# Attention scores from 64-row tiles in alternating halves of the array

**Trace summary.** The page is one execution under the profiler, slowest core; times in us unless marked ns, Lnnn a source line. Parts: engine busy times, 40 slices in busy tenths (PEclk is TensorE's granted clock), DMA queues, the critical chain, the costliest instruction groups (busy, mean ns, idle before and its releaser), DMA issues. The chain is left out here.

```text
span 3669.4 us, 60922 instructions
## 1 busy us (share of the span) xinstructions
PE 3002.7 (82%) x19480; PEld 2149.4 (59%) x19480; DVE 2216.7 (60%) x5286; ACT 1842.6 (50%) x3454; POOL 1552.5 (42%) x1721
## 2 busy tenths in 40 slices
PE   5999999999966564399999319999999999996575
PEld 3666666666655454399999314555555555555464
DVE  4676766676744343444444547777777777774465
ACT  2555555555632231266666325666565565662144
POOL 5364545454436666388888520011011011013456
PEclk8999999999977777699999658999999999995588
DMA  4556565655425554488888972222222222213432
GB/s 108 108 120 108 120 108 119 108 120 108 91 92 173 170 174 163 125 143 144 142 145 145 234 218 46 67 66 60 68 63 58 72 63 56 68 42 132 142 98 87
DMA packets 297166, 410.23 MB, mean 112 GB/s; under 512 B 37534, under 2 KB 243871, under 8 KB 287648
## 3 DMA queue, kind: packets, MB, share of 16 engines
q1 hardware_dynamic: 238880, 317.43, 36.3%
q0 software_dynamic: 57984, 88.91, 12.1%
HBM read 214.31 MB, written 189.27 MB: 110 GB/s over the span
## 5 line engine op out<-in xcount | busy, mean ns | idle before, releaser
L467 ACT ACTIVATE l_probs<-l_ps_exp 128x512 f32<-128x512 f32 (+1 forms) x1792 | 958.7, 568 | 711.8 <-PE l_ps_exp L340 701.0
L317 PE MATMUL l_ps_max<-l_k_stack,l_q_stack 126*128 126x512 f32 (+3 forms) x2048 | 776.0, 409 | 66.4 <-DMA l_k_stack<-l_k_stacked 24.9
L641 DVE TENSOR_REDUCE l_row_max<-l_ps_max 128x1 f32<-128x512 f32 x1024 | 683.4, 686 | 239.1 <-PE l_ps_max L317 217.3
L340 PE MATMUL l_ps_exp<-l_q_stack,l_k_stack 128*128 128x512 f32 (+3 forms) x2048 | 733.0, 400 | 10.3 <-ACT l_probs L467 9.9
L317 PEld LDWEIGHTS l_ps_max<-l_k_stack,l_q_stack 126*128 126x128 f32 x2048 | 400.6, 197 | 366.5 <-DVE l_row_max L641 249.4
L364 PE MATMUL l_ps_o<-l_probs,l_v_ones 128*32 128x512 f32 (+3 forms) x4096 | 477.1, 539 | 19.2 <-POOL l_probs L690 9.9
L340 PEld LDWEIGHTS l_ps_exp<-l_q_stack,l_k_stack 128*128 128x128 f32 x2048 | 380.0, 196 | 186.1 <-ACT l_probs L467 95.1
L717 POOL TENSOR_TENSOR l_x_residual<-l_x_residual,l_b_out 128x1024 f32<-128x1024 f32 x32 | 76.1, 2379 | 758.3 <-DMA l_x_residual<-x 758.3
L1735 POOL DMA_INDIRECT e_sorted_rows<-e_x_rows,e_positions x256 | 268.6, 1049 | 166.3 <-issue 142.2
L690 POOL TENSOR_SCALAR_AFFINE_SELECT l_probs<-l_probs 128x384 f32<-128x384 f32 (+1 forms) x512 | 196.9, 410 | 317.6 <-ACT l_probs L467 317.4
L2050 POOL DMA_INDIRECT e_sum<-e_y_tile,e_x_tile x181 | 280.5, 1550 | 66.1 <-issue 50.4
(11 more groups left out here) (313 smaller groups left out, 7022.0 us busy)
## 6 DMA issues: line engine op xcount, KB each, us to landing
l_q_stack<-l_q_stacked SPq DMA_DIRECT2D x384, 128.0 KB, 4.5
e_x_tile<-e_sorted_rows SPq DMA_DIRECT2D x272, 138.0 KB
l_q_stacked<-l_q_parts SPq DMA_DIRECT2D x32, 1024.0 KB, 5.3
l_k_stack<-l_k_stacked SPq DMA_DIRECT2D x192, 128.0 KB, 6.1
l_x_to_turn<-x SPq DMA_DIRECT2D x32, 512.0 KB, 5.9
l_k_stacked<-l_k_parts SPq DMA_DIRECT2D x16, 1024.0 KB, 5.2
l_x_residual<-x SPq DMA_DIRECT2D x32, 512.0 KB, 5.7
x<-l_y_out SPq DMA_DIRECT2D x32, 512.0 KB, 4.6
```

The source lines that it names most:

```text
L317: mm = pe.matmul(m_ps[:, m_bank(part), col:col + w], qs[0:MAX_ROW, hm, qb * P:(qb + 1) * P], kr, start=True, stop=not causal)
L340: mm = pe.matmul(e_ps[:, e_bank(s, bk), col:col + w], kr, qs[:, s, q0:S], start=True, stop=True)
L467: act.activation(probs[:, g % 2, j, c * S:c * S + width[c]], e_ps[:, e_bank(s, c), 0:width[c]], ACT.Exp, scale=SCALE).then_inc(e_exped, 1)
L641: dve.tensor_reduce(col, m_ps[:, m_bank(part), :], AX.X, ALU.max).then_inc(m_reduced, 1)
```

**Starting point.**

- time, median of 3: 3654.15 us (3651.32 to 3655.94)
- profiled execution: 3671.12 us, span 3669.4 us
- busy: TensorE, its weight loads: 3002.7 us, 2149.4 us
- busy: VectorE, ScalarE, GpSimd: 2216.7, 1842.6, 1552.5 us
- maximum products (L317): busy, mean: 776.0 us, 409 ns, 2048 of them
- exponential products (L340): busy, mean: 733.0 us, 400 ns, 2048
- mask products (L320): busy, mean: 238.9 us, 233 ns, 1024

**Task.**

```python
# first attention layer (causal)
q, k = _rope(q, cos, sin), _rope(k, cos, sin)
scores = jnp.einsum('bhqd,bhkd->bhqk', q, k) * scale
scores = jnp.where(causal, scores, jnp.finfo(jnp.float32).min)
ex = jnp.exp(scores - jnp.max(scores, axis=-1, keepdims=True))
attn = ex / (jnp.sum(ex, axis=-1, keepdims=True) + 1e-08)
o = jnp.einsum('bhqk,bhkd->bhqd', attn, v)
out = jnp.einsum('bsi,oi->bso', o, w_out) + b_out
...
# second attention layer (one k and v for all heads, no mask)
q = hidden_state @ Wq + bq
k = hidden_state @ Wk + bk
v = hidden_state @ Wv + bv
scores = jnp.einsum('bhqd,bkd->bhqk', q, k) * scale
probs = jax.nn.softmax(scores, axis=-1)
out = jnp.einsum('bhqk,bkd->bhqd', probs, v)
```

**Change tried.** The score stacks are kept in the upper or lower 64 partitions, by the parity of the head, with the maxima's two rows at 62 and 63 of the half; the second layer's keys are written to both halves. Score products read 64 (or 62) rows. The transposes of x, of the maxima, of the raw outputs and of v are issued right after the value products. The causal mask and its identity become 32-bit. In the second layer v comes from the same product as k (rows 32 to 47 of its 48 columns) and is transposed. Loads of the stacks are regrouped: four transfers a stack and group of heads in place of three, four for the maxima in place of two. The order in `TURNS` stays.

```diff
-MAX_ROW = P - 2
+ROW_TILE = P // 2
+MAX_ROW = ROW_TILE - 2
...
+    VROW = 2 * HD
+    KV = VROW + HD
...
+    def rows_of(head, n):
+
+        return slice(head % 2 * ROW_TILE, head % 2 * ROW_TILE + n)
+
+    def max_at(head, qb):
+
+        group, j = divmod(head, GH)
+        return (group * GH + j % 2 * 2 + j // 2) * TB + qb
...
 
-        qs = sb("q_stack", [P, H, S], F32R)
-        ks = sb("k_stack", [P, H if causal else 2, S], F32R)
+        qs = sb("q_stack", [P, H // 2, S], F32R)
...
-                                kr = ks[0:MAX_ROW, hm, 0:w] if causal else ks[0:MAX_ROW, par if bm is b else 1 - par, :]
-                                mm = pe.matmul(m_ps[:, m_bank(part), col:col + w], qs[0:MAX_ROW, hm, qb * P:(qb + 1) * P],
+                                r = rows_of(hm, MAX_ROW)
+                                kr = ks[r, hm // 2, 0:w] if causal else ks[r, par if bm is b else 1 - par, :]
+                                mm = pe.matmul(m_ps[:, m_bank(part), col:col + w], qs[r, hm // 2, qb * P:(qb + 1) * P],
                                                kr, start=True, stop=not causal)
                                 if causal:
-                                    mm = pe.matmul(m_ps[:, m_bank(part), col + qb * P:col + w], ident16[:], mask[:],
+                                    mm = pe.matmul(m_ps[:, m_bank(part), col + qb * P:col + w], unit[:], mask[:],
                                                    start=False, stop=True)
                                 if last_of_part[qb]:
                                     mm.then_inc(m_scored, 1)
...
-                            kr = ks[:, s if causal else par, kb * P:(kb + 1) * P]
+                            r = rows_of(s, ROW_TILE)
+                            kr = ks[r, s // 2 if causal else par, kb * P:(kb + 1) * P]
                             w = (S - q0) if causal else S
-                            mm = pe.matmul(e_ps[:, e_bank(s, bk), col:col + w], kr, qs[:, s, q0:S], start=True, stop=True)
+                            mm = pe.matmul(e_ps[:, e_bank(s, bk), col:col + w], kr, qs[r, s // 2, q0:S], start=True, stop=True)
                             if bk not in done[i + 1:]:
                                 mm.then_inc(e_scored, 1)
...
+                        def turns():
+
+                            if not causal and s == V_AT[0] and exists(b + 1):
+                                pe.wait_ge(qk_evac, (b + 2) * NQ)
+                                ps = bank("x0", (v_evac, b + 2))
+                                for t in range(TB):
+                                    mm = pe.transpose(ps[:, t * HD:(t + 1) * HD], kf[VROW:VROW + HD, t * P:(t + 1) * P],
+                                                      ident[VROW:VROW + HD, VROW:VROW + HD])
+                                mm.then_inc(v_made, 1)
+
+                            if s in XT_AT and exists(b + 2):
+                                c = XT_AT.index(s)
+                                pe.wait_ge(xn_landed, (b + 3) * DMA)
+                                ps = bank("x0", (xt_split, (b + 2) * KC + c + 1))
+                                for t in range(TB):
+                                    mm = pe.transpose(ps[:, t * P:(t + 1) * P], xn[:, t, c * P:(c + 1) * P], ident[:])
+                                mm.then_inc(xt_turned, 1)
+
+                            if s % GH == MAX_AT:
+                                bt, gt = (b, g + 1) if g + 1 < GROUPS else (b + 1, 0)
+                                if exists(bt):
+                                    pe.wait_ge(m_reduced, (bt * H + gt * GH + GH) * NM)
+                                    ps = bank("x1", (mx_split, bt * GROUPS + gt + 1))
+                                    pe.transpose(ps[0:GH * TB, 0:P], mx[:, gt * GH * TB:(gt + 1) * GH * TB],
+                                                 ident[:]).then_inc(mx_turned, 1)
+
+                            if s % GH == 2:
+                                bt, gt = (b, g - 2) if g >= 2 else (b - 1, g + 2)
+                                if exists(bt):
+                                    G = bt * GROUPS + gt
+                                    pe.wait_ge(o_evac, G + 1)
+                                    ps = bank("x1", (o_normed, G + 1))
+                                    for t in range(TB):
+                                        mm = pe.transpose(ps[:, t * P:(t + 1) * P], osb[:, t * P:(t + 1) * P], ident[:])
+                                    mm.then_inc(o_turned, 1)
+
                         for step in TURNS:
                             if step == "sums":
                                 sums()
+                                turns()
                             elif step[0] == "max":
                                 row_scores(step[1])
...
                             i = V_AT.index(s)
...
-                            n = P if causal or i < 2 else HD
+                            n = P if causal or i < 2 else KV
                             for c in range(KC):
                                 mm = product(pe, ps[0:n, :], [w[:, c, i * P:i * P + n] for w in wqk],
                                              [x[:, c, :] for x in xt], c == 0, c == KC - 1)
...
                     pool.wait_ge(const_made, 2)
 
-                    pool.affine_select(out=mask[:], in_=mask[:], pattern=[[-1, P]], compare_op=ALU.is_ge,
+                    pool.affine_select(out=mask[:], in_=mask[:].bitcast(F32), pattern=[[-1, P]], compare_op=ALU.is_ge,
                                        fill=MASKED, base=0, channel_multiplier=1)
-                    pool.affine_select(out=ident16[:], in_=ident16[:], pattern=[[-1, P]], compare_op=ALU.is_equal,
+                    pool.affine_select(out=unit[:], in_=unit[:].bitcast(F32), pattern=[[-1, P]], compare_op=ALU.is_equal,
                                        fill=0.0, base=0, channel_multiplier=1)
...
                                 sp.wait_ge(mx_split, bt * GROUPS + gt + 1)
-                                for r in range(2):
-                                    sp.dma_start(qs[MAX_ROW + r:MAX_ROW + r + 1, gt * GH:(gt + 1) * GH, :].bitcast(F32),
-                                                 mh[:, r, :].bitcast(F32)).then_inc(max_landed, DMA)
+                                for half in range(2):
+                                    heads = GH // 2 * TB
+                                    for r in range(2):
+                                        row = half * ROW_TILE + MAX_ROW + r
+                                        sp.dma_start(qs[row:row + 1, gt * GH // 2:(gt + 1) * GH // 2, :].bitcast(F32),
+                                                     mh[half * heads:(half + 1) * heads, r, :].bitcast(F32)
+                                                     ).then_inc(max_landed, DMA)
...
-                                for n, r in enumerate((0, 1, 0)):
-                                    sp.dma_start(ks[n * HD:(n + 1) * HD, 1 - par, :].bitcast(F32),
-                                                 k_parts[:, r, :].bitcast(F32)).then_inc(ks_landed, DMA)
+                                for half in range(2):
+                                    for n, r in enumerate((0, 1, 0)):
+                                        row = half * ROW_TILE + n * HD
+                                        sp.dma_start(ks[row:row + HD, 1 - par, :].bitcast(F32),
+                                                     k_parts[:, r, :].bitcast(F32)).then_inc(ks_landed, DMA)
...
-                            hs = slice(gt * GH, (gt + 1) * GH)
-                            for n, (rq, rk) in enumerate(((0, 0), (0, 1), (1, 0))):
-                                for dram, stack, r in ((q_dram, qs, rq), (k_dram, ks, rk))[:2 if causal else 1]:
-                                    sp.dma_start(stack[n * HD:(n + 1) * HD, hs, :].bitcast(F32),
-                                                 dram[bass.ds(b + 1, 1), r, :, hs, :].rearrange("o d h t -> (o d) h t")
+                            to = slice(gt * GH // 2, (gt + 1) * GH // 2)
+                            for dram, stack, at_row, both_at in ((q_dram, qs, 0, HD), (k_dram, ks, 2 * HD, 0))[:2 if causal else 1]:
+                                for half in range(2):
+                                    row, heads = half * ROW_TILE, slice(gt * GH + half, (gt + 1) * GH, 2)
+                                    sp.dma_start(stack[row + both_at:row + both_at + 2 * HD, to, :].bitcast(F32),
+                                                 dram[b + 1, :, :, heads, :].rearrange("r d h t -> (r d) h t")
                                                  ).then_inc(stack_landed[gt], DMA)
+                                    sp.dma_start(stack[row + at_row:row + at_row + HD, to, :].bitcast(F32),
+                                                 dram[b + 1, 0, :, heads, :]).then_inc(stack_landed[gt], DMA)
...
-    a["l1_wqk"] = chunks(np.concatenate([f["L1_attn_Wq"][:, order], f["L1_attn_Wk"][:, one_head]], 1))
...
```

(3 more changed lines are left out.)

**Predicted.** TensorE was taken to set the pace where the change acts. About 260 us lost in the causal layer, less perhaps 110 us gained in the second, made net +150 us: 3800 us, range 3480 to 4000.

**Outcome.** The kernel now needs 22.0% more time.

The changed kernel takes 4460.16 us (median of 4, 4458.38 to 4464.7) against 3655.05 us, a ratio of 1.220 with a 95% interval of 1.2185 to 1.2216: 805 us slower. Nearly all of it lies in the causal layer. From the first to the last copy of a group's outputs (64 in each layer) that layer took 925 us before and 1667 us after, and its first copy came 30 us later; the second layer took 1051 us before and 1072 us after.

The account below looks back on a forecast made before the run.

Parts of the forecast that it names:

- the sum of +150 us: Whole kernel: net of about 260 us lost in the causal layer and perhaps 110 us gained in the second; slower 0.55.
- I put one change at 0.15 us ... about 260 us: Causal layer: four masks a head make eight shape changes, 1.2 us, less 0.2 us for a pair; 260 us over 256 heads.
- a pair of tiles: Causal layer: two neighbouring score tiles in opposite halves may run together, taking 0.2 us a head off.
- The mask's load also grows towards 197 ns, within that price.: Causal layer: the mask's weight load grows from 98 towards 197 ns, covered by the 0.15 us put on each shape change.
- A slot is 0.23 us ... five slots for eight tiles ... perhaps 110 us: Second attention layer: paired score tiles and dropped v products gain perhaps 110 us after VectorE's work and added changes around projections.
- score tiles that run in pairs: Second attention layer: eight tiles in about five slots of 0.23 us save 0.7 us a head, 177 us over 256 heads.
- small products that go: Second attention layer: 24 small v products, each behind a load of about 0.2 us, go: 4.8 us a batch, 76 us.

**Why the prediction was wrong.**

The main cause of the 805 us is that in the causal layer a half-height score tile and a full-height mask product take turns on TensorE, eight changes of the array's shape a head, around which nothing overlaps: neither the emptying nor the mask's load, which the same change made twice as long; and that TensorE was at the same time granted 0.63 to 0.66 of full speed in this layer where it had 1.00. The layer took 1667 us where it had taken 925 us. With each mask product made of two 64-row products in the half of its score tile, so that the shape stays, the changed kernel took 3817 us in place of 4460 us, although it did 1024 products more, and the clock in the layer came back to 0.89 to 0.91.

The forecast was slower, 3800 us in a range of 3480 to 4000 us. The direction was right, at odds of 0.55 to 0.42, and so was the emptying of the array as one mechanism; a second one, the lower clock, was missing. Of the 655 us by which the sum of +150 us fell short, some 130 us lie in the second attention layer and the rest in the causal one. Step by step:

- **"I put one change at 0.15 us ... about 260 us".** The term itself held: with nothing but half-height maximum products in the causal layer, eight changes a head, the kernel took 3927.76 us, 263 us more (0.13 us a change); with four changes a head 117 us more. That 260 and 263 agree so closely is in part luck: the forecast had taken 0.2 us a head off for a pair of tiles that this run does not have, and part of the 263 us is a lower clock (0.94 over the layer). In the changed kernel, at the full clock, the score part of a head (from its first maximum product to the exponential product of 384 columns) grew from 1.33 to 2.44 us, medians over the heads, 285 us over 256 heads, the 32-bit mask included. The Trainium skill, "TensorEngine Tiling (Array Packing)", Key Properties, says that changing the tiling mode drains the engine; the trace agrees, with 0.51 us for a first score tile and its mask where it was 0.19 us, medians again.
- **"The mask's load also grows towards 197 ns, within that price."** This step failed: the longer load was put at nothing beside the change of shape. Alone, with full-height tiles, the 32-bit mask did cost nothing (ratio 0.9989, 0.9974 to 1.0004). With the shape changing around it, it cost 362 us (4290.15 us with half-height maximum products and the 32-bit mask, against 3927.76 us with the half-height products alone), and taking it back from the changed kernel gave 338 us. About 100 us of the 362 is the longer load at the full clock (from a mask's start to the next product 0.25 against 0.16 us); the rest went with the lower clock, 0.75 to 0.77 against 0.94 to 0.99.
- **The clock was left out of the sum.** Every term was priced at the clock of the kernel before, 1.00 in the causal layer. After the change about 70% of the layer's time ran at the lower level (a mean of 0.65 between 0.50 and 1.00): the same score part takes 2.44 us at 2.4 GHz and 3.81 us at 1.2 GHz, medians over the heads. What the score part does not explain at the full clock, 743 us of growth in the causal layer less 285 us, 458 us, is this clock together with the other parts of the change. An estimate for the clock alone: at the ratio of these two, the 70% of 1667 us at the lower level would have taken some 420 us less at the higher one. The profile's busy share gave no warning: TensorE counted as busy in all 250 of 250 us at 0.66 and in 718 of 760 us at 1.00. The Trainium skill, "TensorE: Matmul & The Clock Gate", Part 1, says that the clock follows how busy the engine has been. The runs agree in part. The mean clock of the causal layer was 0.99 before and 1.00 with the 32-bit mask alone, 0.96 and 0.94 with two and four half-height maximum products a head, 0.74 with four and the 32-bit mask, and 0.65 in the changed kernel. But it was 0.76 in the changed kernel with the bfloat16 mask, which has as many changes of shape and the same mask as the run at 0.94, and 0.87 with the shape kept through the mask; so the changes of shape are not all that lowers it, and the busy share that a profile prints does not show it.
- **"A slot is 0.23 us ... five slots for eight tiles ... perhaps 110 us" in the second layer.** The forecast took 110 us off for score tiles that run in pairs and for small products that go; this term failed too, sign included. The pairs did run: tiles in opposite halves start 0.01 us apart. TensorE was busy less, 896 of 1000 us against 972, and the layer still took 21 us longer from its first to its last group (1072 against 1051 us). Most of the gain became waiting for the two banks of maxima that VectorE empties, 69 us in 1000 where it was 17. The stretch of the kernel before (start:end, us, busy per engine, clock), to set beside the one of 3050 to 4050 us:

```profile
2300.00:3300.00 1000.00, 971.79 (x5204) 543.78 (x5203) 774.24 (x1446) 615.21 (x1126) 118.40 (x105) 0.97 0.27 62
```

Waits of TensorE and of VectorE over these 1000 us of the second layer (waiter, releaser, us, times, longest), after:

```profile
PE l_ps_max L330 <- DVE l_row_max L670: 69.1, 173, 1.0
PE l_ps_x L399 <- DVE l_xT_lo L580: 14.8, 13, 1.1
...
DVE l_row_max L670 <- PE l_ps_max L330: 234.9, 219, 2.8
```

and before:

```profile
PE l_ps_max L317 <- DVE l_row_max L641: 16.6, 42, 0.8
...
DVE l_row_max L641 <- PE l_ps_max L317: 188.1, 214, 2.6
```

A reading that fits, but was not tested: score tiles come in bursts that VectorE (684 ns a reduction) cannot follow, and then it waits in turn, 235 us in 1000 for the next maximum product where it was 188, while the value products and transposes run. The granted clock fell too, 0.94 against 0.97. No run took the second layer's parts apart, so how much of this belongs to the bursts and how much to the moved transposes stays open.

What else stays open: half-height exponential tiles, the moved transposes and the regrouped transfers, which were not run one by one, make up 170 us with the 32-bit mask (4460.16 less 4290.15 us, the run with half-height maximum products and 32-bit mask alone; 148 us of it in the causal layer) and 194 us with the bfloat16 mask (4122.23 less 3927.76 us). And with the shape kept through the mask the kernel is still some 150 us above the one before, 126 us of it in the causal layer, at a clock of 0.89 to 0.91; whether tiles of half height count for less with the clock was not settled.

**What to carry to other kernels.**

Do not put half-height tiles among full-height products: before splitting the array, list the full-height products (masks by an identity, transposes, projections) that stand between the tiles, and count each change of shape at 0.11 to 0.13 us, as here, plus every weight load that no longer hides. Where a small product must stand between tiles, give it the tiles' shape, even at twice the instructions: 1024 more products saved 643 us here. That alone is no gain: with the shape kept, the kernel was still 153 us slower than the one before, so that half-height tiles pay was not shown in any run. A price taken from hidden loads does not hold once nothing overlaps, and a sum that lengthens TensorE's steps needs a second line with the lower clock.

**What the runs showed of the hardware.**

- Half the height did not halve a weight load: at a clock of 1.00 a 32-bit load of 62 rows took 183 ns and one of 126 rows 196 ns.
- Two costs did not add up: half-height maximum products alone cost 263 us, the 32-bit mask alone nothing, both together 634 us (4290.15 less 3655.66).
- Beside a change of shape a mask's load began 0.07 us before the modelled end of the product before it, in bfloat16 as in 32 bits; with every tile at full height it began 0.16 us before that end in bfloat16 and 0.33 us in 32 bits (medians at a clock of 1.00).
- The clock stayed at 0.50 for up to 85 us on end in the changed kernel's causal layer while TensorE counted as busy without a gap; in the kernel before it was never there for longer than 7 us in that layer.
